# A transformer macaron on one core: the key search run beside the first head group's opening, and a plain product for the first 128 queries

## The edit

The search moves out of `indexer` into a class whose VectorE part runs in `attention0`, with the small parts of the first group's weights after its second round. The first group's weights and rotation tables are loaded at the end of `indexer`. In the first group the rotation's swap is a product with a permutation on TensorE, copied by ScalarE; GpSimd does both multiplications, the sum and the low parts of the queries; TensorE waits for the search only ahead of the first scores. In all groups the mask is 384 wide, not 512: queries 0 to 127 of a sequence meet keys 0 to 127 alone, by one product of unsplit fp32 queries and keys; queries 128 to 255 keep three split products over 256 keys. Only their half of the queries is split into high and low parts.

```diff
+class TopK:
...
+    def vector(self, dve, between):
...
+        dve.wait_ge(self.base, 1)
+        nc.vector.tensor_copy(score[:, :, :], work[:, :, :]).then_inc(self.base, 1)
+        dve.wait_ge(self.base, 2)
+        for r in range(self.ROUNDS):
+            for b in range(B):
+                if r:
+                    dve.wait_ge(self.replaced, (r - 1) * B + b + 1)
+                nc.vector.max(max8[:, b, :], work[:, b, :]).then_inc(self.found, 1)
+            for b in range(B):
+                dve.wait_ge(self.found, r * B + b + 1)
+                nc.vector.match_replace(work[:, b, :], max8[:, b, :], work[:, b, :], 10 * NEG).then_inc(self.replaced, 1)
+            between(r)
+        dve.wait_ge(self.replaced, self.ROUNDS * B)
+        nc.vector.tensor_tensor(same[:, :, :], score[:, :, :], work[:, :, :], ALU.is_equal).then_inc(self.compared, 1)
+        dve.wait_ge(self.compared, 1)
+        dve.wait_ge(self.masked, 2)
+        nc.vector.tensor_scalar(c.mask[:, :, P:], same[:, :, :], NEG, None, ALU.mult).then_inc(self.compared, 1)
+class Opening:
...
+    def load(self, sp, g):
+        sp.dma_start(self.raw[:, :], self.c.ins["group0"][g:g + 1, :, :].rearrange("o p n -> (o p) n")
+                     ).then_inc(self.loaded, 16)
+
+    def sync(self, sp):
+        sp.dma_start(self.cosq[64:128, :], self.c.ins["query_cos"]).then_inc(self.tables, 16)
+        sp.dma_start(self.sinq[64:128, :], self.c.ins["query_sin"]).then_inc(self.tables, 16)
+        self.load(sp, 0)
+
...
                 heads(sp, load)
+                opening.sync(sp)
...
-def attention0(c):
+
+def attention0(c, topk, opening, spare):
...
-                sp.dma_start(cosq[pe_rows, :], c.ins["query_cos"]).then_inc(tables, 16)
-                sp.dma_start(sinq[pe_rows, :], c.ins["query_sin"]).then_inc(tables, 16)
-                for g in range(NG0):
+                for g in range(1, NG0):
...
-                    sp.dma_start(raw[:, :], c.ins["group0"][bass.ds(g, 1), :, :].rearrange("o p n -> (o p) n")
-                                 ).then_inc(loaded, 16)
+                    opening.load(sp, g)
...
+                def first_queries():
+
+                    def low(k):
+                        h, half = k // 2, k % 2
+                        pool.wait_ge(q_hi, k + 1)
+                        pool.wait_ge(q_full, k + 3)
+                        nc.gpsimd.tensor_tensor(late(ql, h, half), rest(k), f32(late(qh, h, half)), ALU.subtract
+                                                ).then_inc(q_lo, 1)
+
+                    for k in range(NQ):
+                        par = k % 2
+                        pool.wait_ge(q_plain, k + 1)
+                        nc.gpsimd.tensor_tensor(halves(vc[pe_rows, par, :]), halves(qf[pe_rows, k, :]), wide(cosq),
+                                                ALU.mult).then_inc(q_cos, 1)
+                        pool.wait_ge(q_cos, k + 1)
+                        if k:
+                            low(k - 1)
+                            pool.wait_ge(q_lo, k + 2)
+                        pool.wait_ge(q_swap, k + 1)
+                        nc.gpsimd.tensor_tensor(halves(sw[pe_rows, par, :]), halves(sw[pe_rows, par, :]), wide(sinq),
+                                                ALU.mult).then_inc(q_sin, 1)
+                        pool.wait_ge(q_sin, k + 1)
+                        nc.gpsimd.tensor_tensor(qf[pe_rows, k, :], vc[pe_rows, par, :], sw[pe_rows, par, :], ALU.add
+                                                ).then_inc(q_full, 1)
+                    low(NQ - 1)
+
                 def group(g, first):
-                    for k in range(NQ):
+                    if first:
+                        first_queries()
+                    for k in range(0 if first else NQ):
...
                         out = slot(2 * (u % 2) + h)
-                        pe.matmul(out, c.ident_bf[:, :], c.mask[:, b, :, :].rearrange("p t s -> p (t s)"),
-                                  start=True, stop=False)
-                        for t in range(2):
-                            rows = slice(b * S + t * P, b * S + (t + 1) * P)
-                            q = [x[:, 2 * pr + h, rows] for x in (qh, ql)]
-                            k = [x[:, 2, b * S:(b + 1) * S] for x in (c.UH, c.UL)]
-                            last = passes(pe, out[:, t * S:(t + 1) * S], three(*q, *k), start=False, stop=t == 1)
+                        pe.matmul(out[:, 0:P + S], c.ident_bf[:, :], c.mask[:, b, :], start=True, stop=False)
+                        q = [x[:, 2 * pr + h, b * P:(b + 1) * P] for x in (qh, ql)]
+                        k = [x[:, 2, b * S:(b + 1) * S] for x in (c.UH, c.UL)]
+                        passes(pe, out[:, P:P + S], three(*q, *k), start=False, stop=False)
+                    for h in range(2):
+                        toks = slice(b % 2 * S, b % 2 * S + P)
+                        last = pe.matmul(slot(2 * (u % 2) + h)[:, 0:P], qf[:, 2 * (2 * pr + h) + b // 2, toks], c.KF[:, b, :],
+                                         start=False, stop=True)
                     last.then_inc(scored, 1)
...
+                        pe.wait_ge(q_plain, k + 1)
+                        if k:
+                            pe.wait_ge(q_swap, k)
+                        pe.matmul(swapped_bank, swap[:, :], qf[:, k, :], start=True, stop=True).then_inc(permuted, 1)
...
+                        if first and k:
+                            permute(k - 1)
...
-                    if not first:
+                    if first:
+                        pe.wait_ge(topk.compared, 2)
+                    else:
...
-                        toks = slice(half * HALF, (half + 1) * HALF)
+                        nc.scalar.activation(late(qh, h, half), rest(k), ACT.Copy).then_inc(q_hi, 1)
+
+                    def swapped(k):
+                        act.wait_ge(permuted, k + 1)
+                        act.wait_ge(q_full, k + 1)
+                        nc.scalar.activation(sw[pe_rows, k % 2, :], swapped_bank[pe_rows, :], ACT.Copy).then_inc(q_swap, 1)
+
+                    for k in range(NQ if first else 0):
+                        act.wait_ge(q_prod, k + 2)
+                        if k == 0:
+                            act.wait_ge(swap_made, 3)
+                        nc.scalar.activation(qf[:, k, :], slot((k + 2) % 4), ACT.Copy, scale=scales[:, 0:1]
+                                             ).then_inc(q_plain, 1)
+                        if k:
+                            swapped(k - 1)
+                            q_high(k - 1)
+                    if first:
...
+                    def weights():
...
+                        dve.sem_inc(w_lo, 1)
+
+                    if first:
+                        topk.vector(dve, lambda r: weights() if r == 1 else None)
+                    else:
+                        weights()
...
+                c.KF = sb(l0, "KF", [P, B, P])
...
-                c.IW, c.mask = sb(l0, "IW", [P, TT, IDX_H]), sb(l0, "mask", [P, B, 2, S], BF16)
+                c.IW, c.mask = sb(l0, "IW", [P, TT, IDX_H]), sb(l0, "mask", [P, B, P + S], BF16)
+                spare = Region(c, l0, 4 * T, "a0_spare")
+                topk, opening = TopK(c, l0, spare), Opening(c, l0)
```

More of the change, by code:

```diff
@@ L124, in at_least, with __init__, place @@
         eng.wait_ge(sem, value)
+class Region:
+    def __init__(self, c, ctx, words, name="region"):
+        self.c = c
+        self.base = -(-c.nc.sbuf_base // 32) * 32
+        ctx.enter_context(c.nc.sbuf_tensor(name, [P, words], F32))
+    def place(self, name, word, shape, dtype=F32):
+        return self.c.nc.alloc_sbuf_tensor_at(name, shape, dtype, offset=self.base + 4 * word)
 class Norm:
@@ L985, in _, with __init__ @@
                 nc.vector.tensor_tensor(c.VL[:, :, :], c.V[:, :, :], f32(c.VH[:, :, :]), ALU.subtract).then_inc(v_hi, 1)
-def indexer(c):
+class TopK:
+    ROUNDS = TOPK // 8
+    def __init__(self, c, ctx, spare):
+        self.c = c
+        self.same, self.score, self.work = (spare.place(f"ix_{n}", at, [P, B, S]) for n, at in
+                                            (("same", 0), ("score", 2 * T), ("work", 3 * T)))
+        self.max8 = ctx.enter_context(c.nc.sbuf_tensor("ix_max8", [P, B, 8], F32))
+        sem = lambda n: c.sem(f"ix_{n}")
+        self.base, self.masked, self.found, self.replaced, self.compared = (sem("base"), sem("masked"), sem("found"),
+                                                                            sem("replaced"), sem("same"))
+    def vector(self, dve, between):
+        c, nc = self.c, self.c.nc
+        score, work, same, max8 = self.score, self.work, self.same, self.max8
+        dve.wait_ge(self.base, 1)
[15 more added lines that the diff above has]
+        nc.vector.tensor_scalar(c.mask[:, :, P:], same[:, :, :], NEG, None, ALU.mult).then_inc(self.compared, 1)
@@ new lines, with __init__ @@
+class Opening:
+    def __init__(self, c, ctx):
+        self.c = c
```

(68 more changed lines are left out.)

53 lines of the change are left out of this document (26 added, 27 removed).

## What the kernel has to compute

```python
ik = hidden_states @ idx_wk_w
idx_scores = jnp.einsum('bqn,bnqk->bqk', iw, jax.nn.relu(jnp.einsum('bqnd,bkd->bnqk', iq, ik))) * IDX_D ** (-0.5)
idx_scores = jnp.where(causal, idx_scores, -jnp.inf)
_, topk_idx = jax.lax.top_k(idx_scores, TOPK)          # TOPK = 128
mask = topk_mask & causal
scores = (q_nope . k_nope + q_pe . k_pe) * QKD ** (-0.5)
attn = softmax(where(mask, scores, -inf))
out = (attn @ v) @ o_w                                  # 32 heads
```

## Where the time went without the edit

| what | value |
|---|---|
| median time | 2672.5 us |
| the profiled execution | 2672.99 us, its span 2671.2 us |
| TensorE, VectorE, ScalarE, GpSimd busy over the span | 89%, 59%, 45%, 32% |
| 300 to 344 us: the search's sixteen rounds | VectorE alone |
| 290 to 350 us: TensorE busy, granted clock | 3.98 of 60 us, 0.57 |
| 385 to 400 us: TensorE busy, granted clock | 6.22 of 15 us, 0.66 |
| 460 to 540, 540 to 620, 620 to 700 us: TensorE busy | 71.05, 71.07, 71.05 of 80 us each |
| the same stretches: VectorE, ScalarE busy | about 53 and 49 of 80 us |
| waits of TensorE's products between 460 and 780 us | 12.5 us for `dq_scaled`, 9.9 for `a_ol`, 13.3 for planes |

### Profiler output for the unedited kernel

The page is one execution under the profiler, slowest core; times in us unless marked ns, Lnnn a source line. Parts: engine busy times, 40 slices in busy tenths (PEclk is TensorE's granted clock), DMA queues, the critical chain, the costliest instruction groups (busy, mean ns, idle before and its releaser), DMA issues. The chain is left out here.

```text
span 2671.2 us, 38512 instructions
## 1 busy us (share of the span) xinstructions
PE 2373.8 (89%) x13546; PEld 1970.9 (74%) x13578; DVE 1565.7 (59%) x3018; ACT 1205.3 (45%) x2497; POOL 860.4 (32%) x959
## 2 busy tenths in 40 slices
PE   5589439988898986899799999999999999998998
PEld 3456227766676665688689898988888898987786
DVE  6566866676666765633366666566666666666421
ACT  1345126666565663322355454545454554543311
POOL 0022035355443542003053534434352525321000
PEclk8799769999999998899899999999999999999999
DMA  4022010111101100301101000010101010002200
GB/s 152 21 80 67 20 65 5 56 48 49 51 21 52 52 17 32 109 22 33 40 9 40 10 30 19 1 40 9 40 9 40 9 40 9 9 9 59 72 0 32
DMA packets 64046, 98.68 MB, mean 37 GB/s; under 512 B 6778, under 2 KB 35194, under 8 KB 62330
## 3 DMA queue, kind: packets, MB, share of 16 engines
q1 hardware_dynamic: 54074, 78.50, 9.0%
q10 hardware_dynamic: 9792, 17.83, 2.1%
HBM read 84.51 MB, written 15.99 MB: 38 GB/s over the span
## 5 line engine op out<-in xcount | busy, mean ns | idle before, releaser
L1957 POOL TENSOR_SCALAR a_prob<-a_prob,a_rec 128x768 f32<-128x768 f32 x256 | 233.8, 913 | 587.0 <-DVE a_rec L2226 587.0
L2121 ACT ACTIVATE a_ph<-psum 128x768 fp32r<-128x768 f32 x256 | 208.0, 812 | 429.6 <-PE psum L1998 429.6
L2231 DVE TENSOR_TENSOR a_pl<-psum,a_ph 128x768 fp32r<-128x768 f32 x256 | 244.9, 957 | 116.4 <-ACT a_ph L2121 116.1
L2220 DVE TENSOR_REDUCE a_nmax<-psum 128x1 f32<-128x768 f32 x256 | 244.3, 954 | 54.7 <-PE psum L87 53.6
L87 PE MATMUL psum<-a_ph,a_vh 128*128 128x256 f32 x768 | 234.7, 306 | 10.4 <-DVE a_ol L2237 9.3
L2114 ACT ACTIVATE a_prob<-psum,a_nmax 128x768 f32<-128x768 f32 x256 | 230.0, 898 | 17.6 <-DVE a_nmax L2220 16.4
L87 PE MATMUL psum<-a_pl,a_vh 128*128 128x256 f32 x768 | 216.7, 282 | 0.0
L87 PE MATMUL psum<-a_ph,a_vl 128*128 128x256 f32 x768 | 216.7, 282 | 0.0
L1998 PE MATMUL psum<-ident,a_prob 128*128 128x128 f32 x1536 | 211.3, 274 | 5.4 <-DVE a_pl L2231 2.8
L1998 PEld LDWEIGHTS psum<-ident,a_prob 128*128 128x128 f32 x1536 | 178.6, 140 | 23.1 <-issue 10.5
L87 PE MATMUL psum<-a_kh,a_qh 128*128 128x384 f32 x512 | 173.6, 339 | 1.4 <-DVE a_ql L2245 1.4
(11 more groups left out here) (280 smaller groups left out, 6593.9 us busy)
## 6 DMA issues: line engine op xcount, KB each, us to landing
a_raw<-in_group SPq DMA_DIRECT2D x8, 2048.0 KB, 8.2
a_raw<-in_group SPq DMA_DIRECT2D x8, 1536.0 KB, 7.4
g_wl<-dequantised SPq DMA_DIRECT2D x22, 512.0 KB, 3.6
dq_v<-in_nf ACTq DMA_DIRECT2D x35, 256.0 KB, 2.7
dequantised<-dq_turned ACTq DMA_DIRECT2D x33, 256.0 KB, 2.1
a_raw_o<-in_wo SPq DMA_DIRECT2D x16, 512.0 KB, 3.7
ix_raw<-in_idx_wq SPq DMA_DIRECT2D x16, 256.0 KB, 2.7
g_wl<-dequantised SPq DMA_DIRECT2D x44, 48.0 KB, 2.2
```

The source lines that it names most:

```text
L1957: nc.gpsimd.tensor_scalar(prob[:, v % 2, :], prob[:, v % 2, :], rec[:, v % 2:v % 2 + 1], 1.0, ALU.mult, ALU.mult).then_inc(normed, 1)
L2121: nc.scalar.activation(key_tiles(ph[:, (v // 2) % 2, :, (v % 2) * P:(v % 2 + 1) * P]), turned_banks, ACT.Copy).then_inc(pt_hi, 1)
L2220: nc.vector.tensor_reduce(nmax[:, s:s + 1], c.psum[:, 2 * s:2 * s + 2, 0:HK], mybir.AxisListType.XY, ALU.max, negate=True).then_inc(maxed, 1)
L2231: nc.vector.tensor_tensor(key_tiles(pl[:, m, :, cols]), turned_banks, f32(key_tiles(ph[:, m, :, cols])), ALU.subtract).then_inc(pt_lo, 1)
```

## A guess before measuring

The prediction took every engine to wait for the first scores, and TensorE to bound the score groups. 35 us ahead of the first scores plus 15 in the groups made 50 us: 2622 us, range 2606 to 2642.

## Timing with the edit

The edit saved 2.5% of the run time.

The changed kernel takes 2606.8 us, the median of four runs between 2605.33 and 2608.86, against 2673.3 us for the kernel before, the median of four runs too; the ratio is 0.9753 with a 95% interval of 0.9736 to 0.977. It is 66.4 us faster. The profiled execution of the changed kernel took 2605.33 us, its span 2603.4 us, 67.8 us less than before.

A forecast was written before the change was run, and what follows sets the result against it.

The forecast's parts named there:

- The search beside the opening: Ahead of the first scores: VectorE's search and GpSimd's query blocks run together, ending near 355 us; 35 us saved.
- The 355: Predicted end of search and GpSimd's opening: eight blocks of about 4.9 us, starting some 11 us into the search.
- The feared stretching of the search: Slower case: GpSimd delays first scores to 375 us, plain products cost 0.65 us each; 2687 us, slower at chance 0.04.
- The score products: TensorE, all eight groups: three split products and a quarter mask go, one plain product comes; 0.16 us less per head.
- from TensorE's time to the kernel's: All eight groups: 20 us less TensorE time counted as 15, since TensorE sometimes waits for dequantisation planes.

## Afterwards

### Why the prediction had the direction right and the size too small

Forecast were 2622 us, 50 us less, with 35 us ahead of the first score and 15 behind it. Measured were 2606.8 us, 66.4 less, just inside the lower end of the stated range (2606 to 2642 us); in the traces 40.2 us lie ahead of the first score and 28.0 behind it. The main cause is that the first head group's opening no longer follows the key search but runs beside it: the first score products started at 392.3 us before and at 352.1 after. With only this move undone, the kernel took 2641.9 us, 35.1 us more than the changed one.

**The search beside the opening: right, 5 us too small.** The step was that VectorE's search and GpSimd's opening would end close together near 355 us. They end close together: the search's mask releases the first score at 352.1, and with half the rounds left out the first score came at 349.25, only 2.9 us earlier. Of the missing 5 us, 3 are these 352.1 against 355, and 2 lie in the counting: from 355 to the old 392.3 are 37 us, and 35 were counted. The 355 had a margin without a term in it, as 11 us and eight blocks of 4.9 end at about 350. GpSimd's block was also taken a little too long, with a sum of 1.59 us, read from the old opening, where VectorE subtracted two SBUF tiles at the same time; beside the search the sum takes 1.26 us and a block 4.7. But the mask, not GpSimd, came last, and the first scores need only the first four of the eight low parts. What the move does cost is the whole difference between 44.2 us (from the end of the mask, 348.1, to the first score, before the change) and 40.2: the search starts 1.0 us later behind the block's end, the weights' small parts take 1.9 us between its rounds, and the mask is written in 1.64 us instead of 0.69 beside GpSimd.

**The feared stretching of the search did not come.** The strongest way to a slower kernel was that GpSimd stretches the search. The rounds stayed at 2.95 us. The maximum's median went from 415 to 424 ns, which lies within what variants differ by: in the five others with GpSimd beside the search it was 406 to 427 ns, and 408 with the search alone again. The same way also had each plain product cost 0.65 us; it costs 0.22.

**The score products: 0.16 us a head forecast, 0.19 measured.** The plain product of 128 columns costs 0.22 us, as read off the transposes' pitch; the mask and three split products cost 0.52. For 128 heads that is 24 us of TensorE's time, not 20.

**The step that failed is the one from TensorE's time to the kernel's.** The prediction cut 20 us to 15, because TensorE sometimes waits for planes (the dequantisation work of a later stage that is placed between these products), and counted nothing else; measured were 28.0 us behind the first score. In the units (two heads and one sequence each, from scores to values) the cut is real and larger: 3.0 us of score work less a group, 2.0 us less time (50.2 to 48.2). With TensorE's score work alone put back the kernel took 2626.7 us, 19.9 more. What was left out is the halved splitting of the queries into high and low parts. It shortens the stretch of query products (TensorE forms a group's queries, up to the first score), which contains no score product, from 31.04 to 29.38 us, 1.7 us in a group after the first: with the old scores put back on TensorE and the halved splitting kept, that stretch stayed at 29.2; with whole blocks split again and two query buffers it was 31.0; with only the old waits for two buffers put back the kernel took 2605.8 us, the same as changed. So the waits for planes, which the prediction held against the gain, are where more of it came from: in this stretch TensorE waited 4.9 us before and 3.3 after, of it 2.1 and 0.9 for planes made by ScalarE, which has less to split (2.2 again with whole blocks split). Whether ScalarE's or VectorE's share of the splitting counts more no run separates.

**The two parts help each other.** The halved splitting and the eight query buffers that come with the new scores also shorten GpSimd's blocks in the first group, from 6.8 to 4.7 us: with the whole score part undone and the search move kept, the first score started at 363.0 us, not 352.1, and the kernel took 2640.4. So the parts are not additive: alone they gave 31.5 and 29.9 us, together 66.4.

**The clock, left out of the sum, has a few us on both sides.** With the search ahead of the opening and the new scores kept, the first group took 42.5 us from its first score on at a granted clock of 0.84, against 38.0 us at 0.94 in the changed kernel, where TensorE has been at work during the search. In return the changed kernel's trace has two group boundaries at half clock, the one before the change one, and one more in part.

What stays open: why of the 3.0 us of score work saved in a group's units 1.0 do not arrive; waits of TensorE grew by about 0.6 us a group against the run with the old products, for the rest no wait was found.

Which VectorE work stands beside GpSimd without loss these traces show: the search's maximum, with one input, stayed within 406 to 427 ns in the median beside GpSimd, while the subtraction of two SBUF tiles of 256 columns takes 424 ns at its shortest and up to 1495 beside GpSimd. The Trainium skill says in "SBUF — State Buffer", section "Who interferes with whom", that a VectorE instruction with at most one SBUF input, outside its two-port modes, does not contend with GpSimd, and that one with two SBUF inputs contends with a GpSimd instruction that reads SBUF. This case's traces agree, with the numbers just given. The line of the changed kernel:

```profile
L1708 DVE TENSOR_TENSOR a_ql<-a_qf,a_qh x56: 424/734/1495, 400.9 to 920.4; 128x256 fp32r<-128x256 f32 x56
```

### What to carry to other kernels

When a long serial step on one engine stands ahead of a stage, look which of the stage's preparations the other engines could do meanwhile, and size them by how long they take beside that engine's actual operations, not beside those of the old order. When fewer products also mean less preparation for them, count the preparation as a term of its own: here it gave 1.7 of 3.7 us a group, and, with the buffers that came with it, made the opening fit beside the search. And two parts of a change that share an engine need not add up: alone these gave 31.5 and 29.9 us, together 66.4.

### What the runs showed of the hardware that had not been expected

After some waits TensorE was granted only its lower level, 1.2 GHz. At the end of the group at 469 us of the changed kernel it had waited 2.02 us:

```profile
468.83 0.36 PE L87 MATMUL psum<-a_p0h,VH 128*128 128x256 f32 x1 [2.02 <-DVE a_ol L1750]
```

From 469.5 to 476.5 the granted clock was 0.51, the first of the windows shown above for the query products. The same wait of 2.0 us ends every group after the first, and at most boundaries the clock stayed at 1.00: at one boundary of seven it fell so before the change, at two after it, at three with the old products put back. Groups next to such a stretch took 1.6 to 2.4 us more than 81.7. What decides between the two the traces do not show, so a difference of a few us between variants of this kernel can be the clock's.

VectorE's subtraction of two SBUF tiles takes 0.42 us or more than twice that for the same 256 columns, and which of them goes by what started first. Two pairs of rows of the changed kernel:

```profile
655.33 0.42 DVE L1708 TENSOR_TENSOR a_ql<-a_qf,a_qh 128x256 fp32r<-128x256 f32 x1
655.38 1.53 POOL L1381 TENSOR_TENSOR a_sw<-a_sw,a_sinq 64x512 f32<-64x512 f32 x1 [1.03 <-DVE a_sw L1720]
```

```profile
672.06 1.27 POOL L1381 TENSOR_TENSOR a_sw<-a_sw,a_sinq 64x512 f32<-64x512 f32 x1 [0.34 <-DVE a_sw L1720]
...
672.21 1.40 DVE L1708 TENSOR_TENSOR a_ql<-a_qf,a_qh 128x256 fp32r<-128x256 f32 x1 [0.23 <-ACT a_qh L1577]
```

At 655 the subtraction starts first and is short, and GpSimd's product takes 1.53 us instead of 1.27; at 672 GpSimd's product runs already and the subtraction takes 1.40. It is so throughout the changed kernel's trace: all 28 of these subtractions that started while a GpSimd operation of the queries ran took 1.04 to 1.50 us, the other 28 took 0.42 to 0.43. The end of the search shows the same: GpSimd's sum at 349.19 starts behind VectorE's comparison of two tiles (349.14) and takes 2.29 us instead of 1.26, and the mask starts while that sum runs and takes 1.64 us instead of 0.69.
